# TensorE posts its stage signals from a drain instead of from the last matmul

### What is the reference?

```python
edge_index = jnp.stack([src, dst])
h = jnp.maximum(_layernorm(x), 0.0)
# layer 0: softmax over the edges of a node, for each feature
msg = h[src] + edge_attr
s = msg * beta
m = segment_max(s, dst)
e = exp(s - m[dst])
alpha = e / segment_sum(e, dst)[dst]
x = x + (segment_sum(msg * alpha, dst) @ H + bias + h)
h = jnp.maximum(_layernorm(x), 0.0)
# layer 1: attention with 4 heads
Wx = (h @ W.T).reshape(n, 4, 32)
e = leaky_relu(Wx[src] . a[:32] + Wx[dst] . a[32:])
m = segment_max(e, dst)
ex = exp(e - m[dst])
alpha = ex / segment_sum(ex, dst)[dst]
x = x + elu(segment_sum(alpha * Wx[src], dst))
```

### What was edited?

In eight places of the edge loops (three stages of layer 0, five of layer 1, `segment_sums` serving both layers) the semaphore is posted by a drain instruction of TensorE that stands behind the stage's last matmul, and no longer by the matmul. A drain lets the engine finish what was issued before it. The matmuls, their order, the waits and the counts of the semaphores stay as they were. This makes 3 drains for a group in layer 0 and 5 in layer 1.

```diff
@@ segment_sums
                         ins = pe.matmul(where[:, j, bass.ds(off, P)], what[:, slot, b, :], onehot[:, s, b, :],
                                         start=(b == 0), stop=(b == GB - 1), skip_group_check=True)
-                ins.then_inc(k["summed"], 1)
+                pe.drain().then_inc(k["summed"], 1)
@@ turn0
-                ins.then_inc(L0["msgT"], 1)
+                pe.drain().then_inc(L0["msgT"], 1)
@@ unturn0
-                ins.then_inc(L0["unturned"], 1)
+                pe.drain().then_inc(L0["unturned"], 1)
@@ onehotT1
-                ins.then_inc(L1["onehotsT"], 1)
+                pe.drain().then_inc(L1["onehotsT"], 1)
@@ targets1
-                ins.then_inc(L1["targets"], 1)
+                pe.drain().then_inc(L1["targets"], 1)
@@ turn1
-                ins.then_inc(L1["msgT"], 1)
+                pe.drain().then_inc(L1["msgT"], 1)
@@ unturn1
-                ins.then_inc(L1["unturned"], 1)
+                pe.drain().then_inc(L1["unturned"], 1)
```

### Where does the old version spend its time?

One profiled execution on the slowest core, in us unless ns is written; L12 is line 12 of the kernel. 1 busy time (PEld: TensorE's weight loads), 2 busy tenths in 40 slices (PEclk: granted clock), 3 DMA queues, 4 the chain that ended last, 5 costly groups with the idle time before them and its releaser, 6 DMA issues.

```text
span 2265.0 us, 62161 instructions
## 1 busy us (share of the span) xinstructions
PE 1935.1 (85%) x14541; PEld 1705.5 (75%) x14542; DVE 1986.6 (88%) x3873; ACT 1417.4 (63%) x3494; POOL 1640.5 (72%) x1739
## 2 busy tenths in 40 slices
PE   2788888888888888888979999989899999999996
PEld 1676777777677767766768888888888888888886
DVE  7898999989898989989759889888888888898986
ACT  3576777777776767677734555555555555555556
POOL 4777777777777777777617777777777777777775
PEclk9999999999999999999868999999999999999999
DMA  6444444444444444444023333333333333333331
GB/s 207 115 133 130 134 125 133 131 133 136 122 132 131 136 132 130 130 131 131 15 74 61 61 59 60 59 58 59 59 59 59 59 59 59 59 59 59 59 60 67
DMA packets 318697, 213.52 MB, mean 94 GB/s; under 512 B 169938, under 2 KB 279074, under 8 KB 318642
## 3 DMA queue, kind: packets, MB, share of 16 engines
q0 software_dynamic: 53184, 112.31, 20.2%
q1 hardware_dynamic: 264608, 100.15, 17.1%
q10 hardware_dynamic: 850, 0.43, 0.1%
HBM read 200.69 MB, written 10.29 MB: 93 GB/s over the span
## 4 chain that ended last, share of the span: by engine, by line
POOL 26%; issue 24%; DVE 18%; PE 18%; DMA 10%; ACT 2%; SPq 1%; POOLq 1%; DVEq 1%; ACTq 0%
POOL ring_h L658 19%; PE sums L1386 8%; POOL msg L689 6%; DVE seg_max L1123 5%; DMA msg<-wx_dram,meta_g 5%; DVE sums L1118 5%; DMA ring_h<-h_dram,meta_g 4%; PE banks L1495 2%; PE banks L1477 1%; DVE onehot L1102 1%; PE banks L1504 1%; PE banks L1486 1%; PE sums L1443 1%; DVE prod L1284 1%; PE banks L1506 1%
## 5 line engine op out<-in xcount | busy, mean ns | idle before, releaser
L689 POOL DMA_INDIRECT msg<-wx_dram,meta_g x831 | 789.2, 950 | 300.8 <-issue 214.1
L658 POOL DMA_INDIRECT ring_h<-h_dram,meta_g x831 | 784.7, 944 | 280.4 <-issue 250.3
L1386 PE MATMUL sums<-onehot,prod 128*128 128x128 f32 x3296 | 683.1, 290 | 20.0 <-issue 7.9
L1386 PE MATMUL sums<-onehot,wgt 128*128 128x128 f32 x3296 | 667.2, 286 | 0.0
L1386 PEld LDWEIGHTS sums<-onehot,prod 128*128 128x128 f32 x3296 | 526.8, 201 | 56.2 <-issue 55.3
L1386 PEld LDWEIGHTS sums<-onehot,wgt 128*128 128x128 f32 x3296 | 529.6, 202 | 0.0
L783 ACT ACTIVATE acc<-sums 128x1022 f32 x410 | 419.5, 1023 | 0.1
L817 ACT ACTIVATE banks<-ring_h,sign 128x512 f32<-128x512 f32 x208 | 143.9, 692 | 288.5 <-DMA ring_h<-h_dram,meta_g 282.2
L1405 PEld LDWEIGHTS sums<-neg_ident,seg_max 128*128 128x128 f32 x1664 | 221.0, 193 | 100.7 <-issue 100.2
L1395 PE MATMUL banks<-ident,msg 128*128 128x128 f32 x832 | 137.0, 288 | 170.9 <-DVE msg L1141 170.8
L1118 DVE TENSOR_TENSOR_SCAN sums<-flags,seg_max,banks 4x512 f32<-4x512 bf16 x207 | 264.1, 1276 | 7.0 <-PE banks L1495 4.4
(11 more groups left out here) (215 smaller groups left out, 2878.1 us busy)
## 6 DMA issues: line engine op xcount, KB each, us to landing
msg<-in_edge_attr SPq DMA_DIRECT2D x207, 256.0 KB, 2.8
flags<-flag_dram SPq DMA_DIRECT2D x52, 512.2 KB
window<-wx_dram SPq DMA_DIRECT2D x832, 2.0 KB
ring_h<-h_dram,meta_g POOLq DMA_INDIRECT x831
msg<-wx_dram,meta_g POOLq DMA_INDIRECT x831
wx_dram<-msg SPq DMA_DIRECT2D x13, 272.0 KB, 2.1
nodes<-in_x SPq DMA_DIRECT2D x6, 512.0 KB, 6.9
h_dram<-acc SPq DMA_DIRECT2D x12, 256.0 KB
```

The lines of the kernel that those rows point to most:

```text
L658: pool.indirect_dma_start(hg[0:n, s % HRING, b, :], None, h_dram, bass.IndirectOffsetOnAxis(ap=meta_g[0:n, s, b:b + 1], axis=0)).then_inc( ...
L689: pool.indirect_dma_start(msg[0:n, s, b, :], None, wx_dram, bass.IndirectOffsetOnAxis(ap=meta_g[0:n, s, b:b + 1], axis=0)).then_inc(L1["ga ...
L1386: ins = pe.matmul(where[:, j, bass.ds(off, P)], what[:, slot, b, :], onehot[:, s, b, :], start=(b == 0), stop=(b == GB - 1), skip_group_ch ...
```

### How fast was the old version?

| | |
|---|---|
| time before, median of 3 runs | 2270.95 us (2268.7 to 2272.85) |
| the profiled execution's own time | 2266.78 us |
| its span in the profile | 2265.0 us |
| mean granted clock of TensorE | 0.952 of full |
| busy share: TensorE matmul, weight load | 85%, 75% |
| busy share: VectorE, ScalarE, GpSimd | 88%, 63%, 72% |
| TensorE busy, 200 to 1000 us (layer 0) | 671.88 us of 800 |
| TensorE busy, 1200 to 2200 us (layer 1) | 922.72 us of 1000 |
| TensorE granted clock in these two stretches | 1.00 and 0.94 |

### Did it help?

The kernel now needs 56.9% more time.

The changed kernel takes 3564.72 us (median of 8 runs, 3560.6 to 3565.39) against 2271.7 us of the kernel before in the same comparison: a ratio of 1.5688, 95% interval 1.567 to 1.5705. It is slower by 1293 us.

The account below looks back on a forecast made before the run. GpSimd's gathers were taken to pace both loops at 5.0 us a group. Layer 1 overran TensorE's room by 0.6 us over 208 groups, 125 us, layer 0 nearly nothing: 2271 + 120 = about 2390 us, range 2275 to 2550 us.

Parts of the forecast that it names:

- the price of a stage boundary: Ends of TensorE's stages: each drain exposes 0.17 us, 0.47 us before the sums; about 1.0 us a group in layer 1.
- The pace before: Both edge loops: GpSimd's gathers, 1.25 us each, set 5.0 us for a group of four.
- room: TensorE's idle time within the 5.0 us of a group: 0.8 us in layer 0, 0.39 us in layer 1.
- The rival: TensorE's queue handles drains almost free, gathers keep the pace, time stays at 2271 us; within 0.2% was given 19%.
- The boundary ahead of unturn1: Layer 1, before unturn1: TensorE mostly waits there anyway, so the drain adds nothing.
- The register block: Register load and arithmetic ahead of the sums, partly hidden under four transposes: a drain there costs an estimated 0.3 us more.
- Layer 0: Three drains a group in layer 0: 0.64 us more against 0.8 us of idle time, so nearly nothing.

### Why was the prediction wrong?

The prediction was 2390 us, with a range up to 2550 us. The measured time is 3565 us. Slower was right, and so was the kind of mechanism for a part of it: drains hold back TensorE's own stream until TensorE and not GpSimd sets the pace. The size was off by a factor of eleven. Two steps failed: the price of a stage boundary was too small (1.0 us a group in layer 1 where 2.6 us were measured, 0.64 us in layer 0 where it was about 1.9 us), and TensorE's clock, which fell, was not in the sum at all.

**The main cause.** A drain at the end of each stage stops TensorE's own stream: the next stage's weight loads, waits and register arithmetic no longer run under the matmuls that are still in flight. This leaves gaps at every stage boundary, and in layer 1 these gaps bring TensorE's granted clock from 0.94 to 0.56 of full (filled with work while the drains stayed, they let it rise again to 0.73 and 0.89), that is to its lower level of 1.2 GHz for most of the time (of the two levels, 1.2 and 2.4 GHz, a mean of 0.56 is the lower one for 88%). The measured 1293 us divide so (the rows, found in different ways, add to 1304 us):

| part | how it was found | us |
|---|---|---|
| layer 0, gaps at full clock | kernel with drains in layer 0 alone: 2494.5 against 2267.1 | 227 |
| layer 1, gaps at full clock | 7.07 us a group with all drains where the clock was 1.00, against 5.02 before; times 208 | 426 |
| layer 1, slow clock | 10.2 us a group in the changed kernel against 7.07; times 208 | 651 |

The two rows of layer 1 add to 1077 us; the direct difference of the changed kernel and the one with drains in layer 0 alone is 1070 us. The 7.07 us come from groups of a kernel that had all drains and two matmuls put into one of the gaps, without moving what follows it (0.97 us from the end of onehotT1 to the start of the sums, with them and without). Without the fall of the clock the gaps alone would have given about 2271 + 653 = 2924 us, an estimate from these rows, which is already above the range.

**The pace before.** The prediction said that GpSimd's gathers, 1.25 us each, paced both loops at 5.0 us a group and that TensorE had 0.8 us of room in layer 0 and 0.39 us in layer 1. Nothing speaks against it: in the trace of before a gather starts 0.30 us behind the last one nearly every time, and with drains in layer 0 alone layer 1 kept its 5.0 us a group.

**The rival, a drain that costs nothing since the sequencer runs on, 2271 us.** It is out: TensorE stands idle for 0.23 us at least behind each drain. What a drain costs is not that other engines hear of the result later, either: with the signals put back on the matmuls and the drains kept as bare instructions the kernel took 3560.2 us, 1293 us above the kernel before as with the change.

**The price of a boundary.** The prediction took 0.17 us for an ordinary boundary, read from how far a matmul's row reaches beyond the start of the next one, and 0.47 us for the one ahead of the sums. This term was too small by a factor of two to three. From the start of a stage to the start of the next, at full clock; the column with drains is read from the kernel with two matmuls in the gap ahead of the sums:

| layer 1, TensorE | before | with drains | more |
|---|---|---|---|
| unturn1 to turn1 | 0.56 | 0.92 | 0.36 |
| turn1 to onehotT1 | 0.44 | 0.92 | 0.48 |
| onehotT1 to sums1 | 0.65 | 1.60 | 0.95 |
| sums1 to targets1 | 1.86 | 2.35 | 0.49 |
| targets1 to unturn1 | 1.58, of it 0.64 idle | 1.28 | 0.34 but for the idle time |

The rows of the column before that no view above shows are these (onehotT1 starts at 1703.36):

```profile
1702.36 0.38 PE L1504 MATMUL banks<-drop,head_spread 4*128 4x1 f32 x2 [0.32 <-DVE drop L1130]
...
1702.92 0.60 PE L1495 MATMUL banks<-ident,logit 128*4 128x128 f32 x4
...
1704.01 0.46 PE L1386 MATMUL sums<-onehot,prod 128*128 128x128 f32 x2
...
1705.87 0.95 PE L1486 MATMUL banks<-window,onehotT 128*128 128x4 f32 x8
...
1707.45 0.38 PE L1504 MATMUL banks<-drop,head_spread 4*128 4x1 f32 x2 [0.64 <-DVE drop L1130]
```

The 0.17 us are only the pipelined end of the last matmul. Behind it TensorE stands idle for another 0.23 to 0.33 us after each drain, even where it waits for no other engine. What it does in this time the traces don't show; that the sequencer starts the next stage afresh is the likely reading. The sum is 2.6 us a group where the prediction had 1.0 us; with 0.64 us idle in this group before, the room was overrun by 2.0 us and not by 0.6 us. The boundary ahead of unturn1, which the prediction left out as idle anyway, cost 0.34 us too, once the idle time was used up.

The Trainium skill, "TensorE: Matmul & The Clock Gate", section "Step-by-step: what each phase is for", says that the end of one matmul's way through the array overlaps the start of the next, and that the sequencer doesn't wait for it. By this a drain gives up the overlap and the head start of the sequencer; the trace agrees, with 0.34 to 0.95 us more from stage to stage in layer 1.

**The register block.** The prediction gave the load and arithmetic of the column offsets 0.3 us more. With them TensorE is idle for 0.98 us before the sums. With the block moved ahead of the drain in layer 1 the gap was 0.23 us, so the block is worth 0.75 us of it, and the kernel took 3414.7 us, 150 us less. The 0.26 us that the prediction read as the gap left by the block before stood in the row of the weight loads; the matmuls of the sums started 0.05 us behind the end of onehotT1's transposes, so in the kernel before the block was hidden almost whole.

**Layer 0.** The prediction had 0.64 us more against 0.8 us of room, so nothing. Its sum left out a term: three drains at its own prices, 0.17 us twice and 0.47 us ahead of the sums, are 0.81 us. That would still have been nothing against 0.8 us. A group takes 6.06 to 6.15 us and not 5.0, and 227 us are lost. The start of the sums alone lies 2.03 us behind that of the last matmuls of the stage before, and no longer 0.89 us. It is the same mis-sized term: 1.06 us more a group on top of the 0.8 us of room make about 1.9 us of added time. That the register block fills this gap too is carried over from layer 1; no run moved it in layer 0.

**The clock.** This step was missing altogether, and it is the largest part. The prediction took every duration of TensorE as fixed. The trace of before had the warning: the clock of layer 1 was 0.94 and not 1.00, and its timeline held stretches in which a pair of matmuls of the sums came 0.43 us behind the last pair and not 0.22 us:

```profile
1709.74 0.64 PE L1386 MATMUL sums<-onehot,prod 128*128 128x128 f32 x2
...
1710.17 0.63 PE L1386 MATMUL sums<-onehot,wgt 128*128 128x128 f32 x2
```

In the changed kernel, in windows of 1 us:

```profile
2698.00:2699.00 1.00, 1.00 (x6) 0.97 (x5) 0.00 (x0) 0.00 (x0) 0.00 (x0) 0.50 0.00 0
2699.00:2700.00 1.00, 0.68 (x6) 0.41 (x4) 0.67 (x1) 0.42 (x2) 0.00 (x0) 0.77 0.00 0
2700.00:2701.00 1.00, 0.77 (x8) 0.71 (x8) 0.20 (x2) 1.00 (x3) 0.93 (x1) 1.00 0.00 0
2701.00:2702.00 1.00, 0.68 (x8) 0.58 (x9) 0.35 (x2) 0.46 (x3) 0.69 (x2) 1.00 0.29 61
2702.00:2703.00 1.00, 0.68 (x6) 0.40 (x4) 0.55 (x1) 0.53 (x2) 0.70 (x2) 0.94 0.11 26
2703.00:2704.00 1.00, 0.66 (x4) 0.26 (x2) 0.97 (x2) 0.28 (x1) 0.69 (x2) 0.50 0.21 52
...
2707.00:2708.00 1.00, 1.00 (x7) 1.00 (x6) 0.00 (x0) 0.00 (x0) 0.00 (x0) 0.50 0.00 0
2708.00:2709.00 1.00, 0.67 (x4) 0.39 (x3) 0.55 (x1) 0.30 (x2) 0.00 (x0) 0.50 0.08 2
```

The column before the last two is the granted clock. It rises from 0.50 to 1.00 at the end of sums1, which kept TensorE busy throughout, and is back at 0.50 in the window from 2703 us, behind three stages with a gap between each (busy 0.77, 0.68, 0.68). It does not rise every time: the sums of the next group kept TensorE just as busy, and the clock stayed at 0.50 (the last two lines). So the runs don't show what decides when it rises. The gaps themselves don't change with the clock (0.33, 0.23, 0.32, 0.32 and 0.98 us at either level), but the eight float32 matmuls of the sums take 3.75 us at half clock and 2.03 us at full (the latter in the kernel with two matmuls added), from the start of the first to the end of the last. That the clock sets the time, and doesn't merely go along, was shown by work put into the gaps: with two matmuls behind one drain the clock of layer 1 was 0.73 and the kernel took 3312.8 us; with eight spread over four drains it was 0.89 and 3293.7 us, both at least 250 us below the change, though they do more. The drains stayed in both, so it is the gaps that a drain leaves, and not the drain as such, that go with the low clock. One gap alone is not enough: with the register block moved, which cut the longest gap to 0.23 us, the clock of layer 1 was still 0.57. Why the gaps of layer 0 leave its clock at 1.00 is open.

The Trainium skill, same page, section "A second HAM failure mode: psum-queue depth-cycling", tells of a kernel in which short idle times between groups of matmuls make the gate swing between half and full clock. The trace of layer 1 agrees, with 0.50 and 1.00 inside one group of 10 us.

### What carries over to other kernels?

Where an engine's stages follow each other closely, let the last instruction of a stage post the signal; a drain there costs what the engine's stream had prepared ahead of it, and here that was 0.34 to 0.95 us a boundary in layer 1. If a drain can't be avoided, put register loads and arithmetic ahead of it. Before adding gaps to TensorE look at its granted clock in that stretch: where it already swings a little, small gaps can cost more through the clock than by themselves (651 us against 426 us in layer 1).

### What did the hardware show that was not expected?

The mean busy share doesn't tell the clock. Layer 0 with drains is busy for 76% of the time at a clock of 1.00, layer 1 with drains for 78% at 0.56.

The clock did not follow the added work in order: with no, two, five and eight matmuls a group put into the gaps, whose results nobody reads, layer 1 had 0.56, 0.73, 0.67 and 0.89, and the kernel took 3565, 3313, 3539 and 3294 us. With five, the time from group to group (10.2 us) was that of the change. Why five do less than two is open; their places differ as well as their number, and no run separates these.

A releaser named by the trace can be wrong behind a drain: the 0.98 us before the sums of layer 0 are put down to a one-hot of VectorE that these sums don't need, as it belongs to a group four steps later; where no other engine's signal came at that time, the same 0.98 us are put down to nothing.
